# Packing the small loads of a setup stage, and moving weight splits and buffer clears between stages

### What is the reference?

```python
# layer 0: attention, then a feed-forward of width 1024
ada = silu(cond) @ ada_w.T + ada_b            # gamma1, gamma2, scale1, scale2, shift1, shift2
x1 = ln(x) * (scale1 + 1) + shift1
q, k, v = heads(x1 @ mat_qkv_w.T + qkv_bias)  # 16 heads of 16 channels
q = l2norm(q) * exp(minimum(scale_mul, log(100))); k = l2norm(k)
o = softmax(q @ k.T) @ v
x = x + (o @ proj_w.T + proj_b) * gamma1
x2 = ln(x) * (scale2 + 1) + shift2
x = x + (gelu(x2 @ fc1_w.T + fc1_b) @ fc2_w.T + fc2_b) * gamma2
# layer 1: linear attention
xn = layer_norm(x, norm_g, norm_b)
q = softmax(xn @ Wq + bq, axis=-1); k = softmax(xn @ Wk + bk, axis=1); v = xn @ Wv + bv
y = q @ (k.T @ v)                             # per head
scale, shift = split(silu(cond) @ emb_W + emb_b)
h = layer_norm(y, sn_g, sn_b) * (1 + scale) + shift
x = x + cond * (silu(h) @ out_W + out_b)
```

### Which lines change?

The column vectors (biases and gains with a channel on each partition) come packed in one array of 128 x 32 and are loaded once. In the setup, ScalarE computes SiLU of the condition ahead of the bias loads. `k_pairs`, `v_pairs` and `v_split` are allocated for setup and attention together and are cleared in the setup, by VectorE and GpSimd, in place of steps 1 to 4 of attention. The copy of the transposed condition stands earlier in VectorE's program. The two feed-forward weights share one float32 buffer: fc1 is loaded at step 3 of attention and split at steps 7 (ScalarE) and 8 (GpSimd), fc2 is loaded at step 10 and split at steps 14 and 15. Before, fc1 was split at the end of attention and fc2 was loaded and split in the feed-forward's first steps. The setup of the feed-forward drops its waits on those loads.

```diff
+_COLUMNS = (("L0_cond_ada_b", 6 * NC_), ("L1_cond_emb_b", 2 * NC_), ("L1_cond_sn_g", NC_), ("L1_cond_sn_b", NC_),
+            ("L0_cond_fc1_b", D_FF // P), ("L1_cond_norm_g", NC_), ("L1_cond_norm_b", NC_))
...
+        with ExitStack() as placed:
+            m.allocate_placed(nc, placed)
+            setup(...)
+            attention_pass(nc, m, x, fc1_w, fc2_w)
+        feed_forward_pass(nc, m, wq, wk, wv, bq, bk, bv, out_w)
...
-        self.fc1_full = sb("fc1_full", [P, NC_, D_FF], F32)
+        self.fc_full = sb("fc_full", [P, 2 * D_FF], F32)
...
+        self.v_split = sb("v_split", [P, 4, 2, 2, H // 4, 2 * HD + 1])
+        self.v_pairs = sb("v_pairs", [P, 4, SEQ, 2, 2, H // 4, 2 * HD + 1])
+        self.k_pairs = sb("k_pairs", [P, 4, 2, NC_, SEQ, G_, 2, L])
...
 # setup, ScalarE
             load(act, [(head_scale[:], scale_mul...)], heads_here)
+            load(act, [(m.columns[:], columns)], m.columns_here)
+            load(act, [(b_ada_row[:], row(ada_b[0:2 * C]))], ada_here)
+            act.wait_ge(cond_here, 16)
+            act.activation(cond_act[:], cond_sb[:], ACT.Silu).then_inc(silu_done, 1)
             load(act, [(bias_full[:, i * C:(i + 1) * C], row(b)) for i, b in enumerate((v_bias, proj_b, out_b))],
                  biases_here)
-            load(act, [(b_ada_row[:], row(ada_b[0:2 * C])), (b_ada[:], column(ada_b))], ada_here)
-            load(act, [(b_emb[:], column(emb_b)), (g_sn[:], column(sn_g)), (b_sn[:], column(sn_b))], emb_here)
             load(act, [(m.b_qk[:, 0:C], row(q_bias))], attention_here)
-            act.wait_ge(cond_here, 16)
-            act.activation(cond_act[:], cond_sb[:], ACT.Silu).then_inc(silu_done, 1)
-            load(act, [(m.b_fc1[:], column(fc1_b)), (m.b_fc2[:], row(fc2_b))], m.ff_here)
-            load(act, [(m.g_norm3[:], column(norm_g)), (m.b_norm3[:], column(norm_b))], m.linear_here)
+            load(act, [(m.b_fc2[:], row(fc2_b))], m.ff_here)
 # setup, GpSimd
+            pool.memset(m.v_pairs[:], 0.0)
+            pool.memset(m.v_split[:, :, :, LO, :, 2 * HD:], 0.0)
+            pool.memset(m.v_split[:, :, :, HI, :, 2 * HD:], 1.0)
 # setup, VectorE
+            dve.memset(m.k_pairs[:], 0.0)
+            dve.wait_ge(transposed, 1)
+            dve.tensor_copy(cond_t[:], ...).then_inc(cond_t_made, 1)
             dve.wait_ge(heads_here, 16)
...
-            dve.wait_ge(transposed, 1)
-            dve.tensor_copy(cond_t[:], ...).then_inc(cond_t_made, 1)
             dve.wait_ge(biases_here, 16 * 3)
...
 # attention
+    FC1_AT, FC1_SPLIT, FC2_AT, FC2_SPLIT = 3, 7, 10, 14
...
+                if isinstance(t.n, int) and t.n == FC1_AT:
+                    sp.dma_start(m.fc_full[:]..., fc1_w...).then_inc(m.ff_here, 16)
                 if isinstance(t.n, int) and t.n < GROUPS - X_PARTS[2]:
                     ...
-                if isinstance(t.n, int) and t.n == GROUPS - X_PARTS[2] - 1:
-                    sp.dma_start(m.fc1_full[:], fc1_w...).then_inc(m.ff_here, 16)
+                if isinstance(t.n, int) and t.n == FC2_AT:
+                    sp.wait_ge(fc_lo_made, 1)
+                    sp.dma_start(m.fc_full[:]..., fc2_w...).then_inc(m.fc2_here, 16)
...
-                if isinstance(t.n, int) and t.n < 4:
-                    pool.memset(v_pairs[:, t.n], 0.0).then_inc(cleared, 1)
-                    pool.memset(v_split[:, t.n, :, HI, :, VW - 1:VW], 1.0).then_inc(ones_set, 1)
-                    pool.memset(v_split[:, t.n, :, LO, :, VW - 1:VW], 0.0).then_inc(ones_set, 1)
...
-            pipeline(pool, [(5, normalise), (1, rstd_of), (12, add), (2, x1_low), (8, e_lo), (8, split_fc1),
-                            (1, clear_v)])
+            pipeline(pool, [(5, normalise), (1, rstd_of), (12, add), (2, x1_low), (8, e_lo), (0, split_fc)])
...
+                for w, n, here, count in ((m.w_fc1, FC1_SPLIT, m.ff_here, 2), (m.w_fc2, FC2_SPLIT, m.fc2_here, 1)):
+                    if isinstance(t.n, int) and t.n == n:
+                        act.wait_ge(here, 16 * count)
+                        act.activation(flat(w[:, HI]), m.fc_full[:], ACT.Copy).then_inc(fc_hi_made, 1)
...
-                if isinstance(t.n, int) and t.n < 4:
-                    dve.memset(k_pairs[:, t.n], 0.0).then_inc(k_cleared, 1)
...
 # feed-forward
-            sp.dma_start(fc2_full[:], fc2_w.rearrange(CHUNKED, p=P)).then_inc(fc2_here, 16)
             sp.dma_start(m.w_out3[:], out_w.rearrange(CHUNKED, p=P)).then_inc(m.linear_here, 16)
-            sp.wait_ge(w_lo_made, 1)
...
-            run(pool, [(2, shift), (2, split_fc2), (0, rstd_of), (5, update), (5, add), (3, h_low_odd)])
+            run(pool, [(2, shift), (0, rstd_of), (5, update), (5, add), (3, h_low_odd)])
...
-            run(act, [(0, split_fc2), (4, load_gain), (2, x2_high), (3, gelus), (3, split_qvk3)])
+            run(act, [(4, load_gain), (2, x2_high), (3, gelus), (3, split_qvk3)])
...
                 if isinstance(t.n, int) and t.n == 0:
-                    dve.wait_ge(m.linear_here, 16 * 3)
                     dve.tensor_copy(b_norm3_wide, m.b_norm3[:, :, None].to_broadcast([P, NC_, P])
```

More of the change, by code:

```diff
@@ L15 @@
+import itertools
 import math
@@ L90, in pipeline @@
         step(0, s, True)
+_COLUMNS = (("L0_cond_ada_b", 6 * NC_), ("L1_cond_emb_b", 2 * NC_), ("L1_cond_sn_g", NC_), ("L1_cond_sn_b", NC_),
+            ("L0_cond_fc1_b", D_FF // P), ("L1_cond_norm_g", NC_), ("L1_cond_norm_b", NC_))
 def condition_kernel(nc, x, cond, qkv_w, q_bias, v_bias, scale_mul, proj_w, proj_b, ada_w, ada_b,
-                     fc1_w, fc1_b, fc2_w, fc2_b, norm_g, norm_b, wq, bq, wk, bk, wv, bv,
-                     emb_w, emb_b, sn_g, sn_b, out_w, out_b, out):
+                     fc1_w, fc2_w, fc2_b, wq, bq, wk, bk, wv, bv, emb_w, out_w, out_b, columns, out):
     with ExitStack() as ctx:
         m = Shared(nc, ctx)
[L99 to L103, removed]
+        with ExitStack() as placed:
+            m.allocate_placed(nc, placed)
+            setup(nc, m, x, cond, qkv_w, q_bias, v_bias, scale_mul, proj_w, proj_b, ada_w, ada_b, fc2_b,
+                  emb_w, out_b, columns)
+            attention_pass(nc, m, x, fc1_w, fc2_w)
+        feed_forward_pass(nc, m, wq, wk, wv, bq, bk, bv, out_w)
         linear_pass(nc, m, cond, out)
@@ L131, in __init__ @@
         self.w_out3 = sb("w_out3", [P, NC_, C], F32)
-        self.fc1_full = sb("fc1_full", [P, NC_, D_FF], F32)
+        self.fc_full = sb("fc_full", [P, 2 * D_FF], F32)
         self.x_here = [ctx.enter_context(nc.semaphore(f"x_here{i}")) for i in range(3)]
+        self.columns_here = ctx.enter_context(nc.semaphore("columns_here"))
+        self.fc2_here = ctx.enter_context(nc.semaphore("fc2_here"))
         self.ff_here = ctx.enter_context(nc.semaphore("ff_here"))
@@ L148, in __init__, with column @@
             self.bias_rows[:, a * C:b * C] for a, b in ((0, 1), (1, 2), (2, 3), (3, 5), (5, 6)))
-        self.b_fc1 = sb("b_fc1", [P, D_FF // P], F32)
-        self.g_norm3 = sb("g_norm3", [P, NC_], F32)
-        self.b_norm3 = sb("b_norm3", [P, NC_], F32)
+        self.columns = sb("columns", [P, sum(n for _, n in _COLUMNS)], F32)
+        at = dict(zip((name for name, _ in _COLUMNS), itertools.accumulate((n for _, n in _COLUMNS), initial=0)))
+        def column(name):
+            return self.columns[:, at[name]:at[name] + dict(_COLUMNS)[name]]
+        self.b_fc1 = column("L0_cond_fc1_b")
+        self.g_norm3 = column("L1_cond_norm_g")
+        self.b_norm3 = column("L1_cond_norm_b")
+        self.b_ada, self.b_emb, self.g_sn, self.b_sn = (
+            column(name) for name in ("L0_cond_ada_b", "L1_cond_emb_b", "L1_cond_sn_g", "L1_cond_sn_b"))
         self.norm_weight = sb("norm_weight", [P, 2 * H], F32)
@@ L158, in __init__, with allocate_placed, sb, setup @@
         self.same_head = sb("same_head", [P, P], F32)
-def setup(nc, m, x, cond, qkv_w, q_bias, v_bias, scale_mul, proj_w, proj_b, ada_w, ada_b,
-          fc1_w, fc1_b, fc2_w, fc2_b, norm_g, norm_b, wq, bq, wk, bk, wv, bv,
-          emb_w, emb_b, sn_g, sn_b, out_w, out_b):
+    def allocate_placed(self, nc, ctx):
+        def sb(name, shape):
+            return ctx.enter_context(nc.sbuf_tensor(name, shape, BF16))
+        self.v_split = sb("v_split", [P, 4, 2, 2, H // 4, 2 * HD + 1])
+        self.v_pairs = sb("v_pairs", [P, 4, SEQ, 2, 2, H // 4, 2 * HD + 1])
+        self.k_pairs = sb("k_pairs", [P, 4, 2, NC_, SEQ, G_, 2, L])
+def setup(nc, m, x, cond, qkv_w, q_bias, v_bias, scale_mul, proj_w, proj_b, ada_w, ada_b, fc2_b,
+          emb_w, out_b, columns):
     with ExitStack() as ctx:
@@ L177, in setup @@
         b_ada_row = sb("b_ada_row", [P, 2 * C])
[L178 to L181, removed]
+        b_ada, b_emb, g_sn, b_sn = m.b_ada, m.b_emb, m.g_sn, m.b_sn
         gamma_rows = sb("gamma_rows", [P, 2 * C])
@@ L221, in row @@
             return a[None, :].to_broadcast([P, a.shape[0]])
-        def column(a):
-            return a.rearrange("(k p) -> p k", p=P)
         def load(eng, loads, signal):
```

(39 more changed lines are left out.)

31 lines of the change are left out of this document (10 added, 21 removed).

### What did one profiled run look like?

The page is one execution under the profiler, slowest core; times in us unless marked ns, Lnnn a source line. Parts: engine busy times, 40 slices in busy tenths (PEclk is TensorE's granted clock), DMA queues, the critical chain, the costliest instruction groups (busy, mean ns, idle before and its releaser), DMA issues. The chain is left out here.

```text
span 1330.0 us, 37647 instructions
## 1 busy us (share of the span) xinstructions
PE 1172.4 (88%) x12222; PEld 857.5 (64%) x12222; DVE 945.9 (71%) x2275; ACT 784.2 (59%) x2143; POOL 846.9 (64%) x1026
## 2 busy tenths in 40 slices
PE   3578898989989884699999999996899999999996
PEld 2356777777777773366666666673566666666664
DVE  3857787878878753764645565624899999999984
ACT  1466676777777762345545454632576767777664
POOL 2556677777777754636666666641467676767677
PEclk9789999999999997699999999997999999999999
DMA  5554233232322322100110101010011111111112
GB/s 160 146 125 105 50 58 62 53 60 56 58 61 54 64 54 71 52 17 16 33 32 16 32 16 32 17 33 0 12 32 43 39 51 39 35 55 35 39 55 73
DMA packets 142576, 67.86 MB, mean 51 GB/s; under 512 B 80432, under 2 KB 141232, under 8 KB 142512
## 3 DMA queue, kind: packets, MB, share of 16 engines
q1 hardware_dynamic: 109904, 40.92, 13.8%
q10 hardware_dynamic: 32608, 26.12, 6.9%
HBM read 41.31 MB, written 8.65 MB: 38 GB/s over the span
## 5 line engine op out<-in xcount | busy, mean ns | idle before, releaser
L1140 PE MATMUL f_ps_h<-f_x_split,w_fc 128*128 128x512 bf16 x768 | 172.9, 382 | 2.2 <-DVE f_biases L1267 1.2
L1113 PE MATMUL f_ps_y<-w_fc,f_h_split 128*128 128x256 bf16 x1536 | 172.7, 273 | 2.3 <-DVE f_branch L1232 2.3
L1113 PEld LDWEIGHTS f_ps_y<-w_fc,f_h_split 128*128 128x128 bf16 x1536 | 150.1, 98 | 23.6 <-issue 3.0
L625 POOL TENSOR_TENSOR e_split<-e_full,e_split 128x1024 bf16<-128x1024 f32 x64 | 136.6, 2134 | 34.1 <-ACT e_full L698 32.8
L1240 DVE TENSOR_TENSOR f_h_split<-f_h,f_h_split 128x512 bf16<-128x512 f32 x64 | 62.5, 979 | 105.9 <-ACT f_h L1097 105.9
L1140 PEld LDWEIGHTS f_ps_h<-f_x_split,w_fc 128*128 128x128 bf16 x768 | 75.4, 98 | 88.8 <-issue 2.8
L1096 ACT ACTIVATE f_h_split<-f_ps_h,b_fc 128x512 bf16<-128x512 f32 x128 | 89.1, 696 | 66.3 <-POOL f_h_split L1047 37.0
L758 PE MATMUL ps_s<-qk_t,k_pairs 128*128 128x64 bf16 x3072 | 102.3, 194 | 13.1 <-DMA k_pairs<-qk_t 10.5
L607 POOL TENSOR_TENSOR x_split<-x_t,x_split 128x256 bf16<-128x256 f32 x64 | 44.5, 696 | 104.3 <-ACT x_split L647 104.3
L758 PEld LDWEIGHTS ps_s<-qk_t,k_pairs 128*128 128x128 bf16 x3072 | 99.7, 99 | 15.9 <-DMA k_pairs<-qk_t 12.0
L1445 POOL TENSOR_TENSOR l_rstd<-l_mean_var,eps_norm 128x2 f32<-128x2 f32 (+1 forms) x73 | 14.1, 194 | 139.0 <-DVE l_mean_var L1638 107.5
(11 more groups left out here) (184 smaller groups left out, 3293.0 us busy)
## 6 DMA issues: line engine op xcount, KB each, us to landing
v_pairs<-v_split SPq DMA_DIRECT2D x128, 66.0 KB, 2.1
k_pairs<-qk_t SPq DMA_DIRECT2D x256, 32.0 KB, 2.2
gain<-gammas SPq DMA_DIRECT2D x64, 128.0 KB, 3.0
f_gain<-gammas ACTq DMA_DIRECT2D x32, 256.0 KB, 4.3
l_gate<-in_cond ACTq DMA_DIRECT2D x128, 64.0 KB, 2.6
out<-x_all ACTq DMA_DIRECT2D x16, 512.0 KB, 3.0
x_all<-in_x SPq DMA_DIRECT2D x13, 512.0 KB, 6.2
w_ada<-in_L_cond_ada_w SPq DMA_DIRECT2D x1, 1536.0 KB, 8.4
```

Source lines behind the costliest of these rows:

```text
L625: pool.tensor_tensor(flat(e_split[a][:, LO]), flat(e_full[:]), flat(e_split[a][:, HI]), ALU.subtract).then_inc(e_lo_made, 1)
L1113: last = pe.matmul(ps_y[:, i], h_split[a][:, hs, f, i * P:(i + 1) * P], m.w_fc2[:, ws, f], start=(f == 0 and k == 0), stop=(f == F_CHUNKS ...
L1140: last = pe.matmul(ps_h[f % 4][:], m.w_fc1[:, ws, c, f * P:(f + 1) * P], x2_split[a][:, xs, c], start=(k == 0 and c == 0), stop=(k == 2 an ...
```

### What were the times without the change?

| | before |
|---|---|
| time, median of 3 | 1329.25 us |
| profiled execution: its own time / its span | 1331.78 us / 1330.0 us |
| busy in the span: PE, PEld | 1172.4 us (88%), 857.5 us (64%) |
| busy in the span: DVE, ACT, POOL | 945.9 us (71%), 784.2 us (59%), 846.9 us (64%) |
| PE busy in 0 to 20 us, 20 to 35 us, 35 to 60 us | 0.66, 9.82, 14.80 us |
| PE busy in 100 to 150 us | 41.74 us |
| PE busy in 540 to 560 us, 560 to 580 us | 14.13, 20.00 us |

### Did it help?

Faster: a run takes 1.4% less time than it did.

The kernel after takes 1312.78 us, the median of 4 runs (1312.10 to 1314.48), beside 1331.87 us before (4 runs, 1326.26 to 1335.27): 19.1 us less by the medians. The ratio on record is 0.9863 (18.2 us) with a 95% interval of 0.9823 to 0.9903; it is not the quotient of the medians, and the interval belongs to it. The profiled execution took 1312.10 us, its span is 1310.4 us, against 1331.78 and 1330.0 us before.

A forecast was written before the change was run, and what follows sets the result against it. The prediction took TensorE to bound the steady stretches, unchanged, with gains where it stands nearly idle: 8 + 6 + 9 - 4 = 19 us, so 1310 us, range 1299 to 1321 us.

The forecast's parts named there:

- Setup: Setup: with packed columns SiLU runs near 5 us in place of 17.95 us, setup ends near 26 us; 8 us saved.
- Attention's first tiles: Attention's first steps: four clears of 1.76 us stand in VectorE's chain before the next tile's evictions; 6 us saved.
- Feed-forward's opening: Feed-forward start: VectorE's needless 4.93 us wait goes, second normalisation takes about 3 in place of 6.70 us; 9 us saved.
- Cost of the early weight splits: Attention near full rate: two splits, each 1.9 us on ScalarE and 4.10 us on GpSimd, slow VectorE; 4 us net lost.
- The strongest way to a slower kernel: Attention: fc1 and fc2 loads delay k and v transfers, splits stall all engines, each 10 us or more; setup stays load-bound; 1333 us.

### Why was the prediction right?

The prediction was 1310 us, and 1312.8 us was measured, 19.1 us less than before. Its sum was 19 us: 8 in the setup, 6 in attention's first tiles, 9 where the feed-forward begins, less 4 for weight splits in attention. **The main cause of the measured outcome is that three stretches in which TensorE stood nearly idle became shorter, because the delays that the prediction named in them went away.** They were the column loads on ScalarE's queue, four clears in VectorE's chain, and VectorE's needless wait for a weight together with GpSimd's split beside its normalisation. The stretches lost 6.9 us of setup, 5.7 us of attention and 8.8 us of the feed-forward's opening by the two traces, with TensorE's busy time unchanged (1172.4 and 1172.7 us). Three kernels, each with one part alone, were 6.1, 7.2 and 6.0 us faster by their medians, 19.3 us together; by the ratios on record they were 5.2, 6.5 and 5.1 us faster, 16.8 us together beside 18.2 us for the whole change, each part with an interval of about 2.6 us to either side.

- **Setup: forecast 8 us, measured 6.9 us.** The prediction said that ScalarE's queue, 7.23 us in issuing one column load, held the setup, and that the landing of the large weights and VectorE's chain would hold it afterwards. Both were right, and it is the packing that freed it. With the columns packed and SiLU still behind the other loads attention began at 26.9 us in place of 34.0 us; with SiLU ahead at 3.8 us but the column loads kept, it began at 35.0 us. The prediction named packing as what let SiLU run early, but an early SiLU alone brought nothing: its result waited for VectorE, which waited for ScalarE's exponential behind the same loads. The Trainium skill, DMA: Bandwidth & Descriptors, section Rules for kernel authors, says that a strided last dimension becomes one descriptor per element. The trace agrees: in the first 27 us 4544 packets of under 512 B became 496, and the seven column vectors that were packed have 4096 elements. The issue of one 2 KB column took 7.23 us where that of the 16 KB packed array took 0.45 us. The 1.1 us that are missing lie behind the large loads, which land later than before: the qkv weight 17.4 us after its issue in place of 13.3 us, the 512 KB weight of layer 1's condition 18.1 us in place of 13.8 us. TensorE waited for the latter until 20.9 us, VectorE's modulation waits for its products, and the stage ends with that modulation at 26.8 us.

The DMA summaries of the first 27 us, before and after:

```profile
DMA packets 6976, 4.74 MB, mean 176 GB/s; under 512 B 4544, under 2 KB 6080, under 8 KB 6976
```

```profile
DMA packets 4159, 6.14 MB, mean 227 GB/s; under 512 B 496, under 2 KB 3135, under 8 KB 4159
```

- **Attention's first tiles: forecast 6 us, measured 5.3 us** up to the first split of the exponentials, and 5.5 us with the clears alone in the setup. The four clears of 1.76 us did stand in VectorE's chain. Put into the setup as one clear of 6.9 us they did not lengthen it (attention began at 33.4 us, before at 34.0 us), since VectorE waits there; with the columns packed it did hold VectorE's copy of the condition, which TensorE waits for, until 9.4 us, but the weight of that product landed only at about 8.7 us.
- **Feed-forward's opening: forecast 9 us, measured 8.8 us.** Two delays stood in a row, and both were read rightly. With the wait alone dropped the opening went from 23.9 to 18.9 us, and VectorE's second normalisation still took 6.70 us beside GpSimd's subtraction of 4.10 us; with the weights alone moved it went to 17.0 us, the normalisation took 2.96 us, and the wait shrank by itself from 4.93 to 1.33 us, since it had been long behind the 1 MB load of fc2. The parts overlap: 5.0 and 6.9 us alone, 8.8 us together, since moving the weights also takes 3.6 us off the wait. The Trainium skill, SBUF — State Buffer, section SBUF: two separate sides, says that VectorE in some modes and GpSimd hold a shared pair of ports exclusively, each for a whole instruction. The trace before agrees: of the four normalisations in those 6.70 us one took 4.14 us, as long as GpSimd's subtraction of 4.10 us, and the shortest 0.40 us.
- **Cost of the early weight splits: forecast 4 us net, measured about nothing net.** This is the term that was mis-sized. The stall is there: behind the split of fc1 TensorE waited 5.58 us, and the next split of the exponentials came 4.5 us later than before. But it is made up for. With the weight loads and splits put back where they were, and all else as after, the 16th tile's split of the exponentials stood 2.3 us earlier, while attention took 484.1 us in all, as it did with them (484.2 us). With the weights alone moved, attention took 488.2 us, where four kernels without that move took 488.4 us on average. The late split of fc1 had stood on GpSimd between attention's last splits of exponentials and its last additions: from the last split of the exponentials to the feed-forward's first statistics 10.7 us passed before and 8.5 us after. Single traces can't settle it to better than some 2 us: a third kernel, with the clears moved and the splits late, took 481.8 us.
- **What hid the error: the setup and the rest of the span.** That the total came out so close to 19 us (19.1 us by the medians, 19.6 us by the traces) is in part luck. Attention was forecast at 6 - 4 = 2 us and gained 5.7 us by the traces; against these 3.7 us stand the 1.1 us missing in the setup, 0.2 us in the opening, and 1.7 us that the kernel after took longer from the feed-forward's first product to the end, a term that the sum did not have. Of the change, only the source of the column vectors and the buffer and earlier loading of layer 1's weights reach into that stretch. It took 783.9 us after; in the seven other profiled kernels it took 781.5 to 782.9 us. So the kernel after lies 1 us outside their spread; noise is likely, but no run isolates it.

The strongest way to a slower kernel, loads that delay the transfers of k and v and splits that stall all engines for 10 us or more, did not come about. With the weights alone moved, GpSimd's 16th split of the exponentials came 1.5 us later after attention's start than before, and nothing of it was left at the stage's end.

The clears alone shortened attention by 8.1 us in one trace, more than the 7.0 us that they took. The spread accounts for that: four kernels with the clears in attention took 486.7 to 489.9 us for the stage, 488.4 us on average; the two with the clears in the setup and attention otherwise as before took 481.8 and 484.1 us, 483.0 us on average. That is 5.4 us, near the 6 us forecast. Why two traces of one program differ by 2 to 3 us is open.

### What carries over to other kernels?

Mark the same event in every stage of both traces before arguing from busy shares: here 19 us came from the openings of three stages, and TensorE's 1172 us of busy time did not change. In an opening, follow each engine's program in order; moving one instruction up helps only if what stands ahead of its consumer is freed too. Work moved from one stage's opening into an earlier stage cost little here, where other work left that stage's end at the same time, so count what leaves as well as what comes. And take a second trace of an unchanged stage first: here that alone moved attention by up to 3 us.

### What did the runs show of the hardware that I had not expected?

- Column loads held up the queue that issues them, but the time does not follow a load's own elements. On ScalarE's queue the 6 KB column of 1536 elements was issued in 0.76 us, the 2 KB column of 512 elements right behind it took 7.23 us, and of two with 256 elements one took 2.68 and one 0.49 us. In four other traces the 2 KB column took 6.80 to 7.92 us. I read it as a queue that waits until elements of the loads ahead have gone; no run isolates that. 128 KB broadcast rows with no column ahead took 0.3 to 0.7 us.

```profile
3.51 0.76 ACTq L228 DMA_DIRECT2D b_ada<-in_L_cond_ada_b  x1
...
14.27 0.49 ACTq L228 DMA_DIRECT2D b_sn<-in_L_cond_sn_b  x1
```

- With the column loads gone, the large loads landed later: the qkv weight, issued at 2.2 us, landed 13.3 to 14.5 us after it in the five kernels with column loads and 17.1 to 17.8 us after it in the three with packed columns. In the latter two more 128 KB broadcast rows (`b_qk`, `b_fc`) were issued by about 7 us, where the kernel before issued them from 14.8 us on. That they are the reason was not tried. With SiLU ahead alone, four broadcast rows were issued from 3.8 to 5.9 us and the weight still landed 13.8 us after its issue.
- A VectorE operation on two elements per partition took 2.58 us beside a GpSimd subtraction of 3.10 us, 0.30 us in another kernel where that subtraction had 0.28 us left to run, and 0.16 us without it. What counted was how much of GpSimd's instruction was left, and not the length of VectorE's.
